# A hand-ordered decoder block on one core: the opening laid out anew, and a new order of pieces

## The chip, the cores and the metric

The kernel runs on one core of one Trainium2 chip. The metric is device time in microseconds (us) of one execution. The engines are PE (TensorE), DVE (VectorE), ACT (ScalarE), POOL (GpSimd) and SP (SyncE); SP and ACT issue the DMAs.

## The reference

Four batch rows of 512 tokens, 128 wide, with a context of 154 rows for each, pass four gated residual steps:

```python
x = x + tanh(g_xattn[0]) * L0_xattn(layernorm(x), ctx, mask, ...)   # 16 heads of 8, keys and values from ctx
x = x + tanh(g_ffn[0])   * L0_ffn(layernorm(x), ...)                # top-2 of 8 experts, and a shared one, 128 -> 512 -> 128
x = x + tanh(g_xattn[1]) * L1_xattn(ctx, ctx, layernorm(x), ...)    # 5 sampled positions for each query and head
x = x + tanh(g_ffn[1])   * L1_ffn(layernorm(x), ...)                # one of 8 linear layers, by logits and noise
```

The sampled attention interpolates between two neighbouring rows of projected keys and values; positions outside the context count as zero, biases included. All in float32.

## The kernel before

Every engine walks the same list of pieces, `ORDER`, written out by hand: a piece is a kind, a batch `b` and sometimes further numbers (`A3.0.1.2` is kind A3, batch 0, heads 4 to 7, unit 2). Each engine runs its own part of a piece, in the order of the list, and semaphores tie the parts together; within an engine nothing overtakes. The kinds:

- K projects the context to the keys of all batches (PE), adds the bias and splits the result into three bf16 parts `ks` (DVE); SP stores them to `scratch_k_parts`. V projects the values of the first attention. Both add their bias; V does so with one-row matmuls into the same accumulation, as T does.
- T.b.0 and T.b.1 build the main rows and the tail rows of batch b's table `TAB` for the sampled attention, keys and values at rows i and i+1. DVE copies each from PSUM into two f16 parts.
- S.0 to S.2 scale three experts' W1 each into two f16 parts, ACT then DVE, through two staging buffers `w1f`; S.2 loads into the first one again once S.0 is done.
- A0a is norm (DVE, with a power on POOL) and transposes; A0b is the query projection, its split into three bf16 parts `qs`, the mask's conversion, the store to `scratch_q_parts` and the reload of keys and queries by head (`KA`, `QA`: six DMAs each). A1.b.0 to 3 compute scores for the maxima: PE alternates with DVE's `nmax` over two PSUM buffers. A2 sends the maxima through memory. A3 computes scores again, exponentials on ACT, and A4a, A4b, A5a, A5b do values, denominators, output projection and the residual.
- W chooses the last linear layer (logs on ACT, selection on DVE). F0a to F0h are the second norm and the gate, F1.b.e.c a piece of expert e's up- and of expert e-1's down-projection, F2 the residual. G0a to G3d are the sampled attention (G0d, G0e: positions to memory and back as rows; G1.b.u: 20 gather units) and the last layer.

`sync` issues the constants (`ld_const`: consts, gates, logits, u, kmask), then context, weights and bias rows (`ld_ctx`), then the tables' weights, W8 and b8 (`ld_tab`), and then walks the list. `scalar` issues X of batch 0, Wq, bq and Wo, waits for these and for `ld_ctx`, and issues all the rest, the experts' weights among it, before its first piece. `gpsimd` clears or fills tiles first (`pre_pool` 1, 2, 3), then does one power for each of 16 norms. `vector` begins with logits and sequence lengths. `split_rows` on DVE splits bias rows into three bf16 rows, at lines 979 to 986; S.0 calls it (lines 1079, 1080).

PE's parts that the change touches are K at line 670, V at 677 and T at 689; SP's A0b at 402, ACT's loads at 485 to 504, POOL's fills at 459 to 475.

Of the kernel before, what the change touches and what calls it, by code (L numbers as in the profile page):

```python
# [39 lines left out]
LD_MOE = 6 + NE // 3  # L40
# [26 lines left out]
    F1.1.7.0 G2c.0.0 F1.1.7.1-3 F1.1.8.0 G2c.0.1-3 A3.2.0.0-4 A3.2.1.0-1 A4a.2.0 A3.2.1.2-3 A4b.2.0 A3.2.1.4
    G3a.0 G3b.0 A3.2.2.0-1 A4a.2.1 A3.2.2.2-3 A4b.2.1 A3.2.2.4 A3.2.3.0-1 A4a.2.2 A3.2.3.2 G3c.0 F1.1.8.1
    A3.2.3.3 A4b.2.2 A3.2.3.4 F1.1.8.2 G3d.0 A4a.2.3 A4b.2.3 A5a.2 F1.1.8.3 A5b.2 F1.1.9.0-3 F0a.2 F2.1 F0b.2
    F0c.2 F0g.2 F0h.2 F1.2.0.0-2 G0a.1 F1.2.0.3 F1.2.1.0 F0d.2 A0a.3 A0b.3 G0b.1 F1.2.1.1 G0c.1 G0d.1 G0e.1  # L70
    G1.1.0 F1.2.1.2 G1.1.1 F1.2.1.3 F1.2.2.0-2 G1.1.2-3 F1.2.2.3 G1.1.4-5 F0e.2 F1.2.3.0 G1.1.6-8 F1.2.3.1-3
    F1.2.4.0-1 G1.1.9 F1.2.4.2-3 G1.1.10-13 F1.2.5.0-1 G1.1.14 F1.2.5.2-3 F1.2.6.0 G1.1.15 F1.2.6.1
    G1.1.16-17 F1.2.6.2 G1.1.18-19 F1.2.6.3 F1.2.7.0-3 A1.3.0-3 A2.3 G2a.1 F1.2.8.0-3 G2b.1 G2c.1.0-1
    F1.2.9.0 G2c.1.2 A3.3.0.0-4 A3.3.1.0-1 A4a.3.0 A3.3.1.2-3 A4b.3.0 A3.3.1.4 A3.3.2.0-1 A4a.3.1 A3.3.2.2-3
    A4b.3.1 A3.3.2.4 A3.3.3.0-1 A4a.3.2 G2c.1.3 G3a.1 A3.3.3.2-3 A4b.3.2 A3.3.3.4 G3b.1 A4a.3.3 A4b.3.3 A5a.3
    G3c.1 G3d.1 A5b.3 F1.2.9.1-3 F0a.3 F2.2 F0b.3 F0c.3 G0a.2 G0b.2 F0g.3 F0h.3 G0c.2 F1.3.0.0-3 F1.3.1.0
# [1288 lines left out]
```

## Time and profile before

| | |
|---|---|
| median of 3 runs (lowest to highest) | 922.73 us (917.58 to 930.41) |
| profiled execution: its time, its span | 927.0 us, 925.0 us |
| PE busy, share of the span | 690.9 us, 75% |
| DVE, ACT, POOL busy | 472.1, 247.1, 29.2 us |
| mean granted clock | 0.838 |
| chain that ended last, by engine | PE 57%, DVE 14%, issue 13%, DMA 9%, ACT 5% |

The span runs from the first to the last instruction of the profiled execution. Busy time is that in which an engine executes, not that in which it waits. The granted clock is a share of 2.4 GHz. In the views below times are in us from the span's start, and in square brackets stands how long the engine had been idle before, and what released it.

### The profile page before, as it was taken

How to read it: one execution, taken by the hardware profiler on the slowest of the kernel's cores; microseconds unless marked ns; L12 is line 12 of the kernel's file. 1: busy time of each engine (PE TensorE's matmuls, PEld its weight loads, DVE VectorE, ACT ScalarE, POOL GpSimd, SP SyncE). 2: the span in 40 equal slices, each digit the busy share in tenths (PEclk: the TensorE clock that was granted, in tenths of full speed). 3: DMA queues.
4: the chain of work that ended last, by engine and by line, in shares of the span. 5: the costliest groups of instructions: out<-in, count | busy, mean ns of one | idle time of the engine just before them, and what ended most of it. 6: DMA issues, size and time to landing. Idle time of an engine off the chain costs nothing.

```text
span 925.0 us, 14753 instructions
## 1 busy us (share of the span) xinstructions
PE 690.9 (75%) x6132; PEld 456.0 (49%) x6132; DVE 472.1 (51%) x1124; ACT 247.1 (27%) x418; POOL 29.2 (3%) x42
## 2 busy tenths in 40 slices
PE   1679698798999857789995439999966999606532
PEld 0353233373527646673443238874353889505532
DVE  5436241544313653566726525656745345597584
ACT  0200132230344613130453213331613433211110
POOL 6000000000000000000000000000000000000000
PEclk9999996596799979795898858996976999857775
DMA  8640000021000048720000286500000556238610
GB/s 219 171 62 0 12 0 0 1 45 17 12 1 1 1 61 234 245 98 1 5 19 1 52 194 196 172 24 5 1 12 0 146 150 190 93 93 230 212 52 11
DMA packets 50577, 70.28 MB, mean 76 GB/s; under 512 B 10975, under 2 KB 38800, under 8 KB 50512
## 3 DMA queue, kind: packets, MB, share of 16 engines
q1 hardware_dynamic: 41020, 63.21, 25.4%
q10 hardware_dynamic: 9492, 6.14, 2.4%
q8 instruction: 48, 0.79, 0.4%
q14 instruction: 17, 0.14, 0.0%
HBM read 65.72 MB, written 3.62 MB: 75 GB/s over the span
## 4 chain that ended last, share of the span: by engine, by line
PE 57%; DVE 14%; issue 13%; DMA 9%; ACT 5%; SPq 1%; POOL 1%; POOLq 0%; DVEq 0%; ACTq 0%
PE DOWN L662 11%; PE UP L826 9%; PE RING L860 5%; PE RING L735 4%; PE RING L738 4%; PE RING L865 3%; DMA OHA<-scratch_positions 3%; PE MISC L627 2%; PE SUM L649 2%; PE MISC L636 2%; PE SUM L648 2%; PE RING L760 2%; PE RING L761 2%; DMA OHA<-scratch_q_parts 2%; DMA QAf<-scratch_q_parts 1%
## 5 line engine op out<-in xcount | busy, mean ns | idle before, releaser
L662 PEld LDWEIGHTS DOWN<-W,hT 128*128 128x128 f32 x1152 | 157.7, 201 | 23.0 <-ACT hT L583 3.1
L662 PE MATMUL DOWN<-W,hT 128*128 128x128 f32 x1152 | 158.9, 285 | 1.6 <-DVE acc L967 1.6
L583 ACT ACTIVATE hT<-UP,b 128x512 f32<-128x512 f32 x144 | 98.8, 689 | 171.9 <-PE UP L826 171.6
L826 PE MATMUL UP<-xnTf,W 128*128 128x512 f16 x432 | 127.1, 410 | 6.2 <-ACT hT L583 5.8
L860 PE MATMUL RING<-TAB,OHA 128*128 128x32 f16 x2560 | 78.2, 179 | 64.5 <-issue 37.6
L860 PEld LDWEIGHTS RING<-TAB,OHA 128*128 128x128 f16 x2560 | 74.7, 98 | 71.0 <-issue 40.9
L1113 DVE TENSOR_REDUCE nmax<-RING 128x3 f32<-128x462 f32 (+1 forms) x96 | 56.0, 586 | 40.1 <-PE RING L738 38.6
L609 ACT ACTIVATE GV<-RING 128x256 f32<-128x256 f32 x80 | 30.8, 385 | 167.2 <-PE RING L865 167.2
L951 DVE TENSOR_SCALAR OHA<-OHA,cst 128x2048 f16<-128x2048 bf16 x80 | 59.7, 748 | 19.0 <-DMA OHA<-scratch_positions 18.5
L826 PEld LDWEIGHTS UP<-xnTf,W 128*128 128x128 f16 x432 | 43.4, 105 | 37.9 <-ACT hT L583 10.5
L1246 DVE TENSOR_TENSOR prod<-RING,Qx 128x256 f32<-128x256 f32 x60 | 25.4, 424 | 68.0 <-ACT GV L609 67.9
L967 DVE SCALAR_TENSOR_TENSOR acc<-DOWN,W,acc 128x128 f32<-128x128 f32 x128 | 36.0, 345 | 44.9 <-PE DOWN L662 39.0
L548 ACT ACTIVATE PT<-RING 128x512 f32<-128x512 f32 x54 | 31.8, 601 | 90.9 <-PE RING L761 67.6
L865 PE MATMUL RING<-TAB,OHA 128*128 128x128 f16 x640 | 55.6, 238 | 0.0
L627 PE MATMUL MISC<-cst,xn 128*128 128x128 f32 x64 | 14.2, 361 | 40.6 <-DVE xn L912 39.7
L479 POOL TENSOR_TENSOR rstd<-ve,mhalf 128x4 f32<-128x4 f32 x16 | 16.1, 1007 | 885.3 <-DVE ve L909 885.3
L865 PEld LDWEIGHTS RING<-TAB,OHA 128*128 128x128 f16 x640 | 42.0, 106 | 0.0
L735 PE MATMUL RING<-mb,identb 128*128 128x462 bf16 (+1 forms) x72 | 36.2, 502 | 6.0 <-DVE nmax L1113 4.1
L1141 DVE RECIPROCAL rden<-MISC 128x16 f32<-128x16 f32 x16 | 4.1, 258 | 66.7 <-PE MISC L777 66.6
L738 PE MATMUL RING<-KA,QAf 48*128 48x154 bf16 x192 | 36.2, 312 | 0.0
L704 PE MATMUL MISC<-brow,wts 1*128 1x128 f32 x64 | 23.2, 459 | 14.4 <-DVE xn L1099 9.7
L627 PEld LDWEIGHTS MISC<-cst,xn 128*128 128x128 f32 x64 | 9.5, 183 | 44.9 <-DVE xn L912 29.0
(297 smaller groups left out, 843.2 us busy)
## 6 DMA issues: line engine op xcount, KB each, us to landing
OHA<-scratch_positions SPq DMA_DIRECT2D x80, 512.0 KB, 5.2
OHA<-scratch_positions SPq DMA_DIRECT2D x64, 160.0 KB, 5.0
hT<-in_w ACTq DMA_DIRECT2D x3, 768.0 KB, 7.0
W<-in_w ACTq DMA_DIRECT2D x3, 768.0 KB
QAf<-scratch_q_parts SPq DMA_DIRECT2D x18, 128.0 KB
...
```

Source lines behind the costliest of these rows:

```text
L548: act.activation(PTs[i % PS], RING[:, i % 2, :], ACT.Exp).then_inc(p_ready, 1)
L583: act.activation(hT[:, i % HS, :], UP[:, i % 2, :], ACT.Silu, bias=b1[:, e, c:c + 1], scale=1.0 / W1SCALE).then_inc(h_ready, 1)
L627: last = pe.transpose(MISC[0:width, t * 128:(t + 1) * 128], src[:, t, :], ident)
L662: last = pe.matmul(DOWN[:, n % 2, t * 128:(t + 1) * 128], hT[:, (k + c) % HS, t * 128:(t + 1) * 128], W2[:, e, c, :], start=(c == 0), stop ...
L735: pe.matmul(o, identb[:], mb[:, t, :].unsqueeze(1).broadcast_to((128, n, S2)), start=True, stop=False)
L738: last = pe.matmul(o[:, k, :], QA[0:QR, h, t * 128:(t + 1) * 128], KA[0:QR, h, :], start=False, stop=(k == n - 1))
L826: last = pe.matmul(UP[:, i % 2, :], W1[:, pw, e, c * 128:(c + 1) * 128], xnTf[:, b % 2, px], start=(n == 0), stop=(n == 2))
L860: pe.matmul(o[:, t, j, :], OHM[:, i % RINGS, j, t * 128:(t + 1) * 128], TAB[:, b, 0, part, quad * NQ + j, :], start=((j, t, part) == (0, 0 ...
L865: last = pe.matmul(o[:, t], OHR[:, (b * NQ + quad) % 2, n, t * 128:(t + 1) * 128], TAB[:, b, 1, part, quad * NQ:(quad + 1) * NQ, :], start ...
L951: dve.tensor_scalar(OHM[:, i % RINGS], JBM[:, i % RINGS], cst[:, C_K0:C_K0 + 1], None, ALU.is_equal).then_inc(oh_ready, 1)
L967: last = dve.scalar_tensor_tensor(out=acc[:, t, :], in0=o, scalar=W9[:, b % 2, t, e:e + 1], in1=acc[:, t, :], op0=ALU.mult, op1=ALU.add)
L1113: dve.tensor_reduce(nmax[:, t, h:h + n], RING[:, i % 2, 0:n * S2].rearrange("p (h k) -> p h k", h=n), AX.X, ALU.max, negate=True).then_inc ...
```

## The change

- SP loads consts alone (`ld_cst`), then context, Wk and bk (`ld_k`), then Wv and the bias rows, now on 128 partitions (`ld_ctx`). Gates, logits, u, kmask, W8 and b8 follow the query loads of batch 0 (`ld_const`), the tables' weights follow K.1 (`ld_tab`).
- K is cut: K.0 projects all keys and splits batch 0's, K.1 splits the rest. For batches 0 and 1 the keys are reloaded before the wait for the queries' store.
- ACT issues X, Wq and bq at the start; small weights after A0a.0, the experts' weights when batch 0's queries have landed.
- POOL does the first norm's power ahead of its fills, and fills a new tile `pickT`.
- V's bias is added by DVE as it copies. T's bias comes from bf16 rows (`b_kv1`, split by the new piece P.0) through `pick` or `pickT`, and keys and values are one 256-column product: 4 matmuls in place of 16.
- The logits and the lengths move from DVE's start into W.0. The output biases of S.0 move to P.0.
- `ORDER` is new throughout; both versions of its first lines stand below. In the rest, pieces of the same kinds stand in another interleaving.

```diff
 ORDER = """
-    K.0 A0a.0 V.0 S.0-1 A0b.0 T.0.0-1 T.2.0 A1.0.0-2 S.2 A1.0.3 A2.0 A3.0.0.0-4 T.3.0 A3.0.1.0-1 A4a.0.0
-    A3.0.1.2 T.1.1 A3.0.1.3 A4b.0.0 W.0 A3.0.1.4 A3.0.2.0-1 A4a.0.1 A3.0.2.2-3 A4b.0.1 A3.0.2.4 A3.0.3.0-1
-    A4a.0.2 A3.0.3.2-3 A4b.0.2 A3.0.3.4 T.1.0 A4a.0.3 A4b.0.3 A5a.0 A5b.0 F0a.0 F0b.0 F0c.0 F0g.0 T.3.1
-    F1.0.0.0-3 F0h.0 F0d.0 F1.0.1.0-1 A0a.1 F1.0.1.2 A0b.1 F1.0.1.3 T.2.1 F1.0.2.0-3 F0e.0 F1.0.3.0-3
+    K.0 A0a.0 A0b.0 K.1 P.0 V.0 A1.0.0-1 T.0.0 A1.0.2 T.1.1 S.0 T.0.1 S.1-2 A1.0.3 T.2.0 A2.0 A3.0.0.0-4
+    T.3.0 A3.0.1.0-1 A4a.0.0 A3.0.1.2-3 A4b.0.0 W.0 A3.0.1.4 A3.0.2.0-1 A4a.0.1 A3.0.2.2-3 A4b.0.1 A3.0.2.4
+    A3.0.3.0-1 A4a.0.2 A3.0.3.2-3 A4b.0.2 T.1.0 A3.0.3.4 A4a.0.3 A4b.0.3 A5a.0 A5b.0 F0a.0 F0b.0 F0c.0 F0g.0
+    T.3.1 F0h.0 F1.0.0.0-3 F1.0.1.0 F0d.0 F1.0.1.1 A0a.1 F1.0.1.2 A0b.1 F1.0.1.3 T.2.1 F1.0.2.0-3 F0e.0
...
-    F2.0 F1.1.0.0-3 F1.1.1.0-2 F0g.1 F1.1.1.3 G0a.0 F0h.1 F0d.1 F1.1.2.0 A0a.2 F1.1.2.1 A0b.2 G0b.0 G0c.0
-    G0d.0 F1.1.2.2-3 F0e.1 F1.1.3.0-3 F1.1.4.0-3 G0e.0 G1.0.0 F1.1.5.0 G1.0.1-10 F1.1.5.1 G1.0.11 F1.1.5.2
+    F1.0.8.0-3 F1.0.9.0-2 F0b.1 F0c.1 F1.0.9.3 F2.0 F1.1.0.0-3 F1.1.1.0-1 F0g.1 F1.1.1.2 G0a.0 F1.1.1.3 F0h.1
+    F0d.1 A0a.2 A0b.2 G0b.0 G0c.0 G0d.0 F1.1.2.0-3 F0e.1 F1.1.3.0-1 G0e.0 G1.0.0 F1.1.3.2 G1.0.1 F1.1.3.3
...
 SP
-            for dst, src in ((cst[:], consts), (gin[:], gates.partition_broadcast(128)),
...
+            sp.dma_start(cst[:], consts).then_inc(ld_cst, 16)
             sp.wait_ge(pre_pool, 1)
-            for dst, src in ((ctxP[:, :, 1:1 + S2], ctxT), (Wk, wk), (bcol[:, 1:2], bk_col), (Wv, wv),
-                             (brow[:], rows.partition_broadcast(RR))):
+            for dst, src in ((ctxP[:, :, 1:1 + S2], ctxT), (Wk, wk), (bcol[:, 1:2], bk_col)):
+                sp.dma_start(dst, src).then_inc(ld_k, 16)
+            for dst, src in ((Wv, wv), (brow[:], rows.partition_broadcast(128))):
                 sp.dma_start(dst, src).then_inc(ld_ctx, 16)
...
 SP, A0b
                     sp.wait_ge(qs_ready, b + 1)
                     sp.dma_start(dq[b].rearrange("s e q -> e s q"), qs[:]).then_inc(qs_out, 16)
+                    if not past[b]:
+                        sp.wait_ge(kparts_out, 16 if b == 0 else 32)
+                        sp.wait_ge(pre_pool, 2)
+                        load_keys()
                     sp.wait_ge(qs_out, 16 * (b + 1))
                     if past[b]:
...
+                    if b == 0:
+                        for dst, src in ((W8, w8.rearrange("o d e -> d o e")), (b8, b8_src.partition_broadcast(RR)),
+                                         (gin[:], gates.partition_broadcast(128)),
+                                         (lg[:, 0, :], logits.partition_broadcast(128)),
+                                         (lg[:, 1, :], u.partition_broadcast(128)),
+                                         (km, kmask.rearrange("b k -> (b k)").partition_broadcast(128))):
+                            sp.dma_start(dst, src).then_inc(ld_const, 16)
...
 POOL
+            inverse_root(0)
             for t, v in ((one_col, 1.0), (VH, 0.0), (VT, 0.0), (KA0, 1.0), (r1[32:33, :], 1.0), (W9, 1.0)):
                 step(pool.memset(t[:], v))
...
+            step(pool.memset(pickT[:], 0.0))
+            for p in range(0, RR, 32):
+                step(pool.memset(pickT[p:p + 1, 0, 1:128], 1.0))
+                for two in range(2):
+                    step(pool.memset(pickT[p:p + 1, 1 + two].rearrange("p (j k) -> p j k", j=4)[:, :, 0:KT + 1 - two], 1.0))
...
 ACT, load_rest, called in A0b of batch 0
+                for dst, src in ((Wo[:], wo), (Wr1[:], wr1), (br1[:], br1_col), (Wr2[0:32, :], wr2), (Wr2[32:33, :], br2),
+                                 (b1[:], b1_cols), (B2[:], b2)):
+                    act.dma_start(dst, src).then_inc(ld_moe, 16)
+                act.wait_ge(qa_in, 16 * len(SLOT_Q))
+                for e in range(0, NE, 3):
...
+                act.wait_ge(ld_const, 16 * 6)
+                act.activation(tg[:], gin[:], ACT.Tanh).then_inc(gate_ready, 1)
...
 PE, T
                     if i == 0:
-                        pe.wait_ge(ld_tab, 16 * 4)
+                        pe.wait_ge(ld_tab, 16 * 2)
+                        pe.wait_ge(pre_pool, 2)
+                        pe.wait_ge(bias_ready, 1)
                     take_misc(m)
...
+                    wkv = acc[:, 2:4].rearrange("p w e -> p (w e)")
+                    for two in range(2):
+                        o = MISC[:, two * 256:(two + 1) * 256]
...
+                        pe.matmul(o, valid, b_kv1, start=True, stop=False)
+                        last = pe.matmul(o, rws, wkv, start=False, stop=True)
...
 DVE
-            dve.wait_ge(ld_const, 16 * 5)
+            dve.wait_ge(ld_cst, 16)
...
+                elif kind == "P":
+
+                    dve.wait_ge(ld_ctx, 16 * 2)
+                    split_rows(bparts[:, 0:5 * 128], brow[0:RR, 1:6].rearrange("p a e -> p (a e)")).then_inc(bias_ready, 1)
```

## Rows read from the trace of the kernel before

**Rows 1.** Busy time by stretch; columns: length, busy us (instructions) of each engine, PEclk, DMA share, GB/s.
```profile
0.00:70.77 70.77, 34.37 (x91) 22.28 (x91) 33.19 (x84) 6.21 (x6) 14.11 (x27) 1.00 0.61 148
70.77:102.27 31.50, 22.62 (x89) 7.71 (x90) 17.80 (x37) 0.00 (x0) 0.00 (x0) 1.00 0.04 8
102.27:157.01 54.74, 51.09 (x156) 19.70 (x157) 14.80 (x49) 16.75 (x31) 0.00 (x0) 0.92 0.00 0
```

**Rows 2.** Timeline, PE: K's matmuls, and a pair of T's.
```profile
10.97 2.42 PE L674 MATMUL DOWN<-GV,acc 128*128 128x308 f32 x4 [10.97 <-DMA brow<-in_rows]
...
48.33 0.80 PE L705 MATMUL MISC<-acc,GV 128*128 128x128 f32 x2
```

**Rows 3.** The chain of waits, first batch: start, us, what.
```profile
50.36 2.52 DMA scratch_q_parts<-qs
56.90 13.82 DMA QAf<-scratch_q_parts
...
94.34 0.43 PE MISC L746
...
102.27 0.61 PE RING L760
```

**Rows 4.** Timeline, issues of ACT and SP, and ACT's first table load.
```profile
15.22 0.53 ACTq L497 DMA_DIRECT2D hT<-in_w  x1
...
32.02 1.28 ACT L504 ACT_TABLE_LOAD   x1 [32.02 <-issue]
...
52.90 2.13 SPq L414 DMA_DIRECT2D KA<-scratch_k_parts  x6
```

**Rows 5.** The chain of waits, batch 1: expert pieces, and the queries' reload.
```profile
185.62 0.65 PE UP L826 x3
186.27 0.89 PE DOWN L662 x8
...
201.99 14.20 DMA OHA<-scratch_q_parts
```

**Rows 6.** Timeline, POOL and DVE in the first 22 us.
```profile
2.86 0.12 POOL L469 MEMSET one_col<- 128x16 f32 x1
...
12.58 2.15 POOL L475 MEMSET OHA<- 51x2464 bf16 x1
12.58 2.17 DVE L936 TENSOR_SCALAR sgn<-sgn 128x4 f32<-128x4 f32 x1
...
15.54 0.98 DVE L1002 TENSOR_SCALAR GV<-DOWN,bcol 128x308 f32<-128x308 f32 x2
...
19.65 0.87 DVE L904 BATCH_NORM_STATS2 st<-X 128x6 f32<-128x128 f32 x4
...
21.22 1.01 POOL L479 TENSOR_TENSOR rstd<-ve,mhalf 128x4 f32<-128x4 f32 x1 [6.49 <-DVE ve L909]
```

**Rows 7.** DMA issues, first 120 us; the last number is us to landing.
```profile
bcol<-in_bk_col SPq DMA_DIRECT2D x1, 0.5 KB, 4.3
```

**Rows 8.** Timeline, S and T pieces on ACT and DVE.
```profile
40.04 0.39 ACTq L533 DMA_DIRECT2D hT<-in_w  x1
...
44.02 1.76 DVE L1073 SCALAR_TENSOR_TENSOR W<-hT,W 128x1536 f16<-128x1536 f32 x1
44.73 1.49 ACT L535 ACTIVATE W<-hT 128x1536 f16<-128x1536 f32 x1 [7.98 <-DMA hT<-in_w]
...
53.50 0.69 DVE L1037 CAST TAB<-MISC 128x512 f16<-128x512 f32 x1 [3.17 <-PE MISC L705]
...
60.93 1.19 DVE L1044 CAST TAB<-MISC 32x128 f16<-32x128 f32 x4 [6.00 <-PE MISC L705]
```

**Rows 9.** Timeline, PE: positions of batch 0, and its first gather unit.
```profile
338.09 1.08 PE L627 MATMUL MISC<-cst,pos 128*80 128x128 f32 x4 [6.77 <-DVE pos L1228]
...
359.14 0.95 PE L860 MATMUL RING<-TAB,OHA 128*128 128x32 f16 x32 [1.73 <-DVE OHA L951]
```

**Rows 10.** Busy time of batch 1's stretch from A3 to its last A4.
```profile
250.50:277.26 26.76, 24.54 (x107) 7.26 (x105) 2.77 (x10) 13.95 (x24) 0.00 (x0) 0.94 0.00 1
```

More of the change, by code:

```diff
@@ L39 @@
 HS = 8
-LD_MOE = 6 + NE // 3
+LD_MOE = 7 + NE // 3
 FB = 2
@@ L67 @@
[L67 to L76, printed above, removed]
@@ new lines @@
+    A3.2.0.0 G2c.0.2-3 A3.2.0.1-4 A3.2.1.0-1 A4a.2.0 A3.2.1.2-3 A4b.2.0 A3.2.1.4 A3.2.2.0-1 G3a.0 A4a.2.1
+    A3.2.2.2-3 G3b.0 A4b.2.1 A3.2.2.4 A3.2.3.0-1 G3c.0 F1.1.8.1-3 A4a.2.2 A3.2.3.2-3 A4b.2.2 A3.2.3.4 G3d.0
+    A4a.2.3 F1.1.9.0 A4b.2.3 F1.1.9.1-3 A5a.2 F2.1 A5b.2 F0a.2 F0b.2 F0c.2 F0g.2 F0h.2 F1.2.0.0-3 F1.2.1.0
+    G0a.1 F0d.2 F1.2.1.1-2 A0a.3 A0b.3 G0b.1 F1.2.1.3 F1.2.2.0 G0c.1 F1.2.2.1-3 G0d.1 G0e.1 G1.1.0 F0e.2
+    G1.1.1 F1.2.3.0 G1.1.2 F1.2.3.1 G1.1.3 F1.2.3.2 G1.1.4 F1.2.3.3 G1.1.5 F1.2.4.0 G1.1.6-7 F1.2.4.1-2
@@ new lines @@
+    G1.1.8-9 F1.2.4.3 G1.1.10 F1.2.5.0-3 G1.1.11-12 F1.2.6.0 G1.1.13-14 F1.2.6.1-2 G1.1.15-18 F1.2.6.3
+    F1.2.7.0 G1.1.19 A1.3.0-2 G2a.1 F1.2.7.1 A1.3.3 A2.3 G2b.1 F1.2.7.2-3 F1.2.8.0-3 A3.3.0.0-1 F1.2.9.0
+    A3.3.0.2 G2c.1.0 A3.3.0.3-4 A3.3.1.0-1 A4a.3.0 G2c.1.1-3 A3.3.1.2-3 A4b.3.0 A3.3.1.4 A3.3.2.0-1 G3a.1
+    G3b.1 A4a.3.1 A3.3.2.2-3 A4b.3.1 A3.3.2.4 A3.3.3.0-1 F1.2.9.1 G3c.1 A4a.3.2 A3.3.3.2 G3d.1 A3.3.3.3
+    A4b.3.2 F1.2.9.2-3 F2.2 A3.3.3.4 A4a.3.3 G0a.2 A4b.3.3 A5a.3 A5b.3 G0b.2 F0a.3 F0b.3 F0c.3 F0g.3 F0h.3
@@ new lines @@
+    F1.3.0.0 G0c.2 F1.3.0.1-3 F1.3.1.0-3 G0d.2 F1.3.2.0-1 F0d.3 F1.3.2.2-3 F0e.3 F1.3.3.0-1 G0e.2 F1.3.3.2-3
+    F1.3.4.0 G1.2.0 F1.3.4.1 G1.2.1-2 F1.3.4.2-3 F1.3.5.0 G1.2.3-4 F1.3.5.1 G1.2.5 F1.3.5.2-3 F1.3.6.0-2
+    G1.2.6-10 F1.3.6.3 F1.3.7.0-1 G1.2.11-12 F1.3.7.2-3 F1.3.8.0-3 F1.3.9.0 G1.2.13 F1.3.9.1 G1.2.14 F1.3.9.2
+    G1.2.15 F1.3.9.3 F2.3 G1.2.16 G0a.3 G1.2.17 G0b.3 G1.2.18 G0c.3 G1.2.19 G2a.2 G2b.2 G0d.3 G2c.2.0-3 G0e.3
+    G1.3.0-3 G3a.2 G1.3.4 G3b.2 G1.3.5-7 G3c.2 G1.3.8-9 G3d.2 G1.3.10-19 G2a.3 G2b.3 G2c.3.0-3 G3a.3 G3b.3
@@ L82 @@
+    G3c.3 G3d.3
 """
@@ L391, in _ @@
                 if kind == "K":
-                    sp.wait_ge(ks_ready, 1)
-                    sp.dma_start(dk.rearrange("s e k -> e s k"), ks).then_inc(kparts_out, 16)
+                    cols = slice(0, S2) if b == 0 else slice(S2, B * S2)
+                    sp.wait_ge(ks_ready, b + 1)
+                    sp.dma_start(dk.rearrange("s e k -> e s k")[:, :, cols], ks[:, :, cols]).then_inc(kparts_out, 16)
+                    if b:
+                        for dst, src in ((WkT, wkT), (WvT, wvT)):
+                            sp.dma_start(dst, src).then_inc(ld_tab, 16)
                 elif kind == "A0a":
@@ L459, in _, with inverse_root @@
             pool.memset(GVf[:, 1024:1672], 0.0).then_inc(pre_pool, 1)
-            step(pool.memset(vrow, 0.0))
-            step(pool.memset(vrow[:, 1:1 + S2], 1.0))
             step(pool.memset(mhalf[:], -0.5))
-            step(pool.memset(ones[:], 1.0))
-            for w in range(2):
-                last = pool.tensor_copy(vrowR[:, w], vrow[:, R0 + w:R0 + w + 32].unsqueeze(1).broadcast_to((1, 4, 32)))
-            last.then_inc(pre_pool, 1)
-            pool.wait_ge(pre_pool, 2)
+            def inverse_root(n):
+                pool.wait_ge(var_ready, n + 1)
+                pool.tensor_tensor(rstd[:], ve[:], mhalf[:], ALU.pow).then_inc(rstd_ready, 1)
+            inverse_root(0)
             for t, v in ((one_col, 1.0), (VH, 0.0), (VT, 0.0), (KA0, 1.0), (r1[32:33, :], 1.0), (W9, 1.0)):
@@ L669, in _ @@
                 m = misc_at[piece]
-                if kind == "K":
-                    pe.wait_ge(ld_ctx, 16 * 5)
+                if kind == "K" and b == 0:
+                    pe.wait_ge(ld_k, 16 * 3)
                     for i in range(2):
@@ L677, in _ @@
                 elif kind == "V":
-                    pe.wait_ge(pre_pool, 2)
+                    pe.wait_ge(ld_ctx, 16 * 2)
                     pe.wait_ge(cr_ready, 1)
                     for n in range(B):
-                        for c, (rws, valid) in enumerate((
-                                (ctxP[:, n, 1:1 + KM], ones[:]),
-                                (ctxR[:, n, 1].rearrange("p s k -> p (s k)"), vrowR[:, 1].rearrange("p s k -> p (s k)")))):
-                            o = UP[:, n // 2, (n % 2 * 2 + c) * 128:(n % 2 * 2 + c + 1) * 128]
-                            pe.matmul(o, valid, brow[0:1, 0, :], start=True, stop=False)
-                            last = pe.matmul(o, rws, Wv, start=False, stop=True)
+                        for c, rws in enumerate((ctxP[:, n, 1:1 + KM], ctxR[:, n, 1].rearrange("p s k -> p (s k)"))):
+                            last = pe.matmul(UP[:, n // 2, (n % 2 * 2 + c) * 128:(n % 2 * 2 + c + 1) * 128], rws, Wv,
+                                             start=True, stop=True)
                     last.then_inc(v_ready, 1)
```

167 lines of the change are left out of this document (76 added, 91 removed).

## The prediction

> **What bounds the kernel now.** I read the busy table by stretch first, cut where the first batch changes its work [rows 1]. The reader is to see that the opening, up to the first score matmul at 70.77, has PE busy for 34.4 of 70.8 us, and that no other engine is near full either: it is a chain of waits. In the next two stretches PE is at 72% and 93%. The granted clock reads 1.00 there, but the durations don't bear that out: K's matmuls stream 308 columns in 0.60 us each [rows 2], which is the 1.2 GHz level, so I price PE work in the opening at that level.
>
> The chain of waits comes second [rows 3]: the opening ends with the store of the split queries, at 50.36, and their reload into 48 partitions, which lands after 13.82 us. From the first key issue at 52.90 [rows 4] to the first score matmul are 17.9 us, and no order of loads shortens that: the second batch, with little other traffic, still needs 14.20 for the same reload [rows 5]. So what counts in the opening is when the queries are ready and when SP may issue those loads. Last, I read the timeline for what stood ahead of the queries: a K piece that waited for the tenth load of SP's queue (10.97) [rows 2], constants on DVE until 15.5 [rows 6], V's matmuls, and on DVE two splits of W1 and the bias splits.
>
> **The change, part by part.** I work in the profiled execution's time, 927.0 us for a span of 925.0; the median of the runs is 922.73, so results are scaled by 0.9954 at the end.
>
> *First stage, to A1.0.0.* K now needs the first three loads behind the constants. One took 4.3 us from issue [rows 7], and three issues follow the first memset, which gives about 7.0 (6 to 8.5) in place of 10.97. From K's first matmul to the power on POOL were 10.25 us [rows 2, 6]. DVE came 2.1 of them late, because it was still in its constants (K's matmuls end at 13.39, the bias add begins at 15.54); the split after it, until the norm at 19.65, falls to a quarter of its columns, which I put at 1.6 saved. So the power runs from 13.5 to 14.5. V, the W1 splits, the logits and lengths no longer precede the queries.
>
> Moved with it is POOL's fill. It took 11.9 us, from 2.86 to the end of the last memset at 14.73 [rows 6], and it lay beside loads. Now it starts behind the power and is longer by pickT's ten memsets, 2.7 us (an estimate from 2.15 us for 2464 columns and 0.12 for a tiny one): it ends at 29.1. SP queues the key loads, and behind them the query loads, on its end (pre_pool 2). The other path to the same issue, norm, q matmul, splits and 2.5 us of store, I put at 27 to 32, so POOL decides by little. Beside the fill run the norm's scaling, the mask scaling and the query casts on DVE. What that costs is seen in the old constants [rows 6]: a DVE operation on 128x4 took 2.17 us and ended with POOL's memset. The Trainium skill's SBUF — State Buffer, section "Who interferes with whom", says that a DVE copy, cast or scalar operation in a two-port mode and a GpSimd operation lock each other out for a whole instruction, whichever came first; the trace agrees on the DVE side (the 2.17 above). By that rule POOL too would wait, for some 1.1 us of norm and 2 us of casts and scaling, and the fill would end at 32, 1.4 us later than I sum below. By the rows, where only DVE is seen to wait, it costs POOL between nothing and those 3 us; I take the middle, 1.5. Key issue then at 30.6 (28 to 33), first score matmul at 30.6 + 17.9 = 48.5: **-22.3**. V (now 16 matmul instructions, 5.8 us), K.1 and P.0 lie in the 18 us of reload. If that cover went they would cost PE 5.8 and DVE about 8.
>
> *Second stage, A1.0.0 to A3.0.0.0,* was 31.5. It now holds four table pieces and all three S pieces, of which before only S.2 stood here. A table piece took eight pairs of 0.72, 5.8 us [rows 2]; with one 256-column weight pair it has four f32 instructions of about 0.5 (308 columns took 0.60) and two bf16 ones of half that: 2.5, saving 3.3. On DVE it still takes twice 0.69 for the main rows or twice 1.19 for the tails [rows 8], and an S piece 1.76. PE and DVE alternate, since scores need DVE's maxima to free two buffers. Going down the order, from A1.0.0: two A1 pieces 11.2 (22.6 of PE for four), T.0.0 2.5, A1.0.2 with T.0.0's copies ahead of its maxima 5.8, T.1.1 2.5 and its copies 2.4, S.0 1.8: 26.2. S.2 then waits for its reload of W1, issued when S.0 is done: 4.7 from issue to the scaling on ACT (40.04 to 44.73), 1.5 for that, 1.8 on DVE: 34.2; T.0.1 and S.1 fit into it. The rest of A1.0.3 4.4, T.2.0 with its copies 3.9, and A2's way through memory, 7.9 as before (94.34 to 102.27) [rows 3]: 50.4, or **+18.9**. Bounds: PE's work and A2 alone 40.5; 56 if ACT comes late to S.0. ACT issues the expert weights only when the queries have landed; the same issues held it from 15.22 to 32.02, 16.8 us [rows 4], and with Tanh's table (1.28) and S.0's scaling that makes about 20 to 22, against 24.4 when DVE wants S.0: hidden, with 3 us to spare.
>
> *Third stage, A3.0 to A5a.0,* was 54.7, PE-bound. T.1.1 is gone (-5.8, and 1.7 of open wait for its copies), T.3.0 saves 3.3, T.1.0 about 2.0 (it ran partly at the upper clock). W.0 now brings logits and lengths with it: ACT's logarithms wait for DVE, with two table loads of 1.28 before the next exponential, of which PE can cover two units; I charge 3 (0 to 5). **-9.8**.
>
> *Fourth, to the experts:* T.3.1 saves 3.3; 0.5 comes back, since the gate's chain on DVE is now less covered: **-2.8**. *Second batch:* the keys are issued before the wait for the store, so the 2.1 us of their issue leave the path to A1.1.0: **-2.1**; T.2.1's 1.8 saved lie under the same reload and count nothing.
>
> *The rest of the order.* An expert piece is worth 0.65 + 0.89 = 1.5 us of PE [rows 5]. Three of them now cover the 6.8 us wait for positions of batch 1 that stands open for batch 0 [rows 9] (-4.6), and G0a.2 and G0b.2 move into the norm of batch 3 (-3). Against that, A5a.2 to F0c.2 run with no expert piece between (+4.5), A2.2 is covered by three instead of five (+3). From G0d.0 to G1.0.0 are 21.1 us of load [rows 9]; ten expert pieces covered it, now six, +6.2, but nine more lie inside G1.0, whose own units wait for loads: I take back 7.6. Net **-1.5**, bounds -12 to +12.
>
> Sum: -22.3 + 18.9 - 9.8 - 2.8 - 2.1 - 1.5 = -19.6; 927.0 - 19.6 = 907.4, times 0.9954: **903 us**. The four stages of the opening give 16 together: most of what the first score gains is paid back in the second.
>
> **The rivals.** *A, the upper clock earlier.* Batch 1's stage from A3 to the last A4 took 26.8 us with PE at 0.94 granted [rows 10] where batch 0 took 54.7 with three table pieces. With denser table pieces PE may reach 2.4 GHz near the start of A3.0. Then the third stage is some 30 in place of 45: 888. Against it: the first batch rose only late (0.92 mean, and the low level's durations for most of it), and the scores ahead of it still stream 48 rows. *B, loads collide.* WkT and WvT are issued behind the queries and six small loads on SP's queue, and ACT releases 3.8 MB at the same moment. SP's 1.7 MB and as much of ACT's, at the 245 GB/s of the issues before (4.1 MB by the shapes in 16.8 us [rows 4]), land 12 us after A1.0.0, when T.0.0 wants them at 11; I charge nothing for that. At half the rate PE stands 13 more: 916. The Trainium skill's DMA: Bandwidth & Descriptors, section "Queues, rings and completion order", says that each engine takes a ring's descriptors in order and goes round between rings by packets; that is this rival's mechanism, and the reload's even pace [rows 3, 5] neither shows nor denies it. *C, the new order fills better* than I give it: PE is idle 234 us of the span, 49 of them in the three stretches [rows 1]; 12 of the other 185 gone gives 891. *D, it fills worse:* the covers named above without what I took back, +17: 920. *E, slower:* ACT stands in order behind its own weight issues. If they take longer than the 20 us of cover, S.0, S.2, A1.0.3 and A3.0 move with them, one for one. From 40 us on the gain is gone, at 60 the time is 943. For it: single issues of this group already blocked ACT for several us. Against: 16.8 in all, with SP loading beside. *F, the table pieces don't shrink* (a 256-column f32 pair costs as two of 128, with its weights): four pieces of the opening's critical part give 8 back, 911; K's row speaks against it.
>
> **How the numbers follow.** My forecast 0.40 (own range 894 to 912; 0.24 of it under 904.3), A 0.14, B 0.17, C 0.13, D 0.08, F 0.03, E 0.05. A measurement of this kernel tells 2% from no change, 904.3 to 941.2. Faster: 0.24 + 0.14 + 0.13 = 0.51; slower by over 2% only the far end of E, 0.03; the rest, 0.46, within. The range leaves out E and half of A: 885 to 920.
>
> **What the profile would show.** First score matmul at 48.5 (45 to 52), the key loads issued right after POOL's last memset; DVE operations of 1 to 2 us beside it; a table piece of 2.5 us; A3.0.0.0 near 99; A5a.0 near 144; the first expert piece near 162 in place of 178.4. The prediction is wrong if DVE or ACT, not PE, holds A1.0.2 to A2 for another 10 us, if A3.0 runs at 2.4 GHz from its start, or if G1.0 and G1.1 begin with waits of over 20 us.

## The result, and the profile after

The changed kernel takes 901.73 us (median of 4 runs, 897.78 to 904.01) against 921.13 for the kernel before in the same comparison (4 runs, 917.58 to 930.41): a ratio of 0.9735, with an interval from 0.9691 to 0.9779. A second comparison of the same two kernels gave 898.35 against 926.39, and 0.9712 [0.9671, 0.9753]. The ratios leave out executions in a slower state of the chip and the medians do not, and that of the first comparison is not the quotient of its two medians, which is 0.979. So the gain is 24 to 27 us by the ratios, 19 and 28 by the medians; 20 was forecast (922.73 to 903). The profiled execution shown below is the fastest of its four (897.78 us, span 896.0) and that of before was a long one (927.0), so the two traces lie 29 us apart; I read stages from them, not the total.

The busy table of the changed kernel, cut at the same pieces as [rows 1] and carried on to the experts (A1.0.0, A3.0.0.0, A5a.0, F1.0.0.0); columns as there:

```profile
0.00:47.91 47.91, 9.33 (x26) 5.88 (x27) 24.60 (x59) 1.88 (x2) 16.53 (x32) 0.92 0.46 85
47.91:97.95 50.04, 31.48 (x113) 12.82 (x115) 29.92 (x64) 4.43 (x4) 0.00 (x0) 0.50 0.47 135
97.95:139.05 41.10, 33.18 (x119) 9.86 (x120) 15.23 (x53) 16.73 (x31) 0.00 (x0) 0.75 0.00 1
139.05:155.43 16.38, 8.90 (x33) 5.55 (x34) 6.70 (x27) 2.05 (x4) 1.02 (x1) 0.61 0.00 0
155.43:896.00 740.57, 569.00 (x5737) 394.83 (x5743) 399.54 (x929) 221.93 (x377) 14.11 (x14) 0.82 0.30 80
```

The first score is 22.9 us sooner (47.91 for 70.77); the second stage, with four table pieces and three W1 splits in it, takes 50.0 us for 31.5 and gives 18.5 back. Then come two stages that are shorter although they compute the same attention, the first of them with two table pieces in place of three: 41.1 for 54.7 and 16.4 for 21.4. The experts start 23.0 us sooner, and the rest is 6 us shorter. One thing shifts the second and third figure a little: A3.0.0.0 begins with a mask product (`RING<-mbM,identb`), and in the traces of all runs but the kernel before its record is missing. The place given for A3.0.0.0 is then that of the next product, which follows 0.54 us later in the kernel before. Among the other runs this cancels; against the kernel before, the second stage is some 0.5 us shorter, and the third as much longer, than the tables say.

The timeline of the changed kernel's opening, all engines; it answers to [rows 2, 4, 6]:

```profile
6.18 2.42 PE L691 MATMUL DOWN<-GV,acc 128*128 128x308 f32 x4 [6.18 <-DMA bcol<-in_bk_col]
...
12.71 1.01 POOL L476 TENSOR_TENSOR rstd<-ve,mhalf 128x4 f32<-128x4 f32 x1 [11.30 <-DVE ve L927]
13.67 0.11 POOL L480 MEMSET one_col<- 128x16 f32 x1
...
22.77 0.39 SPq L410 DMA_DIRECT2D scratch_q_parts<-qs  x1
...
27.52 2.55 DVE L988 CAST bparts<-brow 32x640 bf16<-32x640 f32 x1
27.58 2.15 POOL L491 MEMSET OHA<- 51x2464 bf16 x1
29.82 2.12 SPq L406 DMA_DIRECT2D KA<-scratch_k_parts  x6
30.09 0.48 DVE L989 CAST bparts<-brow 32x640 bf16<-32x640 f32 x1
...
31.99 2.15 SPq L421 DMA_DIRECT2D QAf<-scratch_q_parts  x6
```

The reader is to see one line wait for another: the store of the queries is issued at 22.77, but SP issues the keys at 29.82, right behind POOL's last memset (it ends at 29.73), and the queries behind them. On the same lines stands what POOL's fill costs DVE: a cast of 32x640 takes 2.55 us beside the memset and 0.48 without it (the two lines are two casts of one shape; in e4, below, where no memset runs then, the first takes 0.48 as well).

The same timeline in the second stage: the first table piece, what holds DVE, and the way to A3:

```profile
47.91 0.56 PE L750 MATMUL RING<-mb,identb 128*128 128x462 bf16 x1 [10.87 <-DMA QAf<-scratch_q_parts]
...
58.94 0.39 PE L719 MATMUL MISC<-bparts,pickT 96*128 96x256 bf16 x1
59.12 1.06 PE L720 MATMUL MISC<-acc,GV 128*128 128x256 f32 x2
59.98 0.42 PE L719 MATMUL MISC<-bparts,pick 96*128 96x256 bf16 x1
60.19 1.06 PE L720 MATMUL MISC<-acc,GV 128*128 128x256 f32 x2
61.04 0.59 PE L750 MATMUL RING<-mb,identb 128*128 128x462 bf16 x1
...
71.76 1.76 DVE L1101 SCALAR_TENSOR_TENSOR W<-hT,W 128x1536 f16<-128x1536 f32 x1
73.55 0.39 ACTq L547 DMA_DIRECT2D hT<-in_w  x1
...
78.10 1.48 ACT L549 ACTIVATE W<-hT 128x1536 f16<-128x1536 f32 x1 [7.90 <-DMA hT<-in_w]
79.61 1.76 DVE L1101 SCALAR_TENSOR_TENSOR W<-hT,W 128x1536 f16<-128x1536 f32 x1 [0.55 <-ACT W L549]
...
82.10 0.56 PE L750 MATMUL RING<-mb,identb 128*128 128x462 bf16 x1 [6.13 <-DVE nmax L1140]
...
89.54 0.39 PE L761 MATMUL MISC<-cst,nmax 128*64 128x128 f32 x1 [1.60 <-DVE TAB L1053]
...
97.95 0.60 PE L776 MATMUL RING<-QAf,KA 51*128 51x512 bf16 x1 [8.02 <-DMA QAf<-scratch_max_parts]
```

A table piece is six instructions (two of the four products count double, being f32) and takes 2.10 us (58.94 to 61.04), where sixteen took 5.8 [rows 2]. Behind S.0 (71.76) W1's reload, ACT's scaling and DVE's last split follow one another until 81.4, and A1.0.3, which needs DVE's maxima, stands on PE for 6.1 us of that.

### The profile page after: what moved, and what is told of

Its sections match the earlier page's. It is cut to its first block, busy times and chain, and to the rows that moved or that the text cites. A ratio compares the mean times of both kernels' runs of the same rounds, so it can differ in the third digit from the quotient of the medians.

```text
span 896.0 us, 14572 instructions
## 1 busy us (share of the span) xinstructions
PE 651.9 (73%) x6026; PEld 428.9 (48%) x6036; DVE 476.0 (53%) x1131; ACT 247.0 (28%) x418; POOL 31.7 (4%) x47
## 4 chain that ended last, share of the span: by engine, by line
PE 56%; issue 13%; DVE 13%; DMA 8%; ACT 6%; POOL 3%; SPq 1%; POOLq 0%; ACTq 0%; DVEq 0%
PE DOWN L679 12%; PE UP L842 8%; PE RING L878 5%; PE RING L750 5%; PE RING L753 4%; PE RING L883 3%; PE MISC L644 2%; PE MISC L653 2%; PE SUM L666 2%; PE SUM L665 2%; DMA OHA<-scratch_q_parts 2%; PE RING L776 2%; DMA QAf<-scratch_q_parts 2%; PE RING L775 2%; DMA OHA<-scratch_positions 1%
## 5 line engine op out<-in xcount | busy, mean ns | idle before, releaser
L842 PEld LDWEIGHTS UP<-xnTf,W 128*128 128x128 f16 x432 | 42.7, 104 | 39.8 <-ACT hT L600 13.6
L476 POOL TENSOR_TENSOR rstd<-ve,mhalf 128x4 f32<-128x4 f32 x16 | 16.1, 1009 | 853.5 <-DVE ve L927 853.5
L883 PEld LDWEIGHTS RING<-TAB,OHA 128*128 128x128 f16 x640 | 41.1, 105 | 0.1
L776 PE MATMUL RING<-QAf,KA 51*128 51x512 bf16 x48 | 20.9, 436 | 10.5 <-DMA QAf<-scratch_max_parts 9.4
```

What stands on the lines that cost most here:

```text
L776: last = pe.matmul(o, KA[:, h, 0:KM], QA[:, h, :], start=False, stop=True)
L842: last = pe.matmul(UP[:, i % 2, :], W1[:, pw, e, c * 128:(c + 1) * 128], xnTf[:, b % 2, px], start=(n == 0), stop=(n == 2))
L883: last = pe.matmul(o[:, t], OHR[:, (b * NQ + quad) % 2, n, t * 128:(t + 1) * 128], TAB[:, b, 1, part, quad * NQ:(quad + 1) * NQ, :], start ...
```

## The experiments

Ten kernels ran, each against the kernel before on the same chip. Times are medians, ratios are to the kernel before; a place such as "A3.0.0.0 at 93.4" is the start of that piece's first matmul on PE in the profiled execution. The second profile of the changed kernel (after_again) has A3.0.0.0 and F1.0.0.0 1.9 us sooner than the first (0.4 of it at the first score; most of the rest because PE's scores of 462 columns took 0.37 in place of 0.56 us from 63 to 64 and the shorter ones behind them fell likewise, so that S.0 began 1.7 us sooner), so a shift of 2 us there, and of 3 to 6 far behind, is no evidence. The first comparison holds the changed kernel alone, the second e1, e2, e3 and the changed kernel again, the third e4, e5, e7 and e8, the last e6 and e9; in the last three the kernel before had medians of 926.39, 925.95 and 927.55, so across them I compare ratios, and one hundredth of a ratio is 9.3 us.

| kernel | us | ratio [95%] | A1.0.0 | A3.0.0.0 | A5a.0 | F1.0.0.0 |
|---|---|---|---|---|---|---|
| before, profiled | 927.0 | 1 | 70.77 | 102.27 | 157.01 | 178.41 |
| changed | 901.73 | 0.9735 [0.9691, 0.9779] | 47.91 | 97.95 | 139.05 | 155.43 |
| changed, again | 898.35 | 0.9712 [0.9671, 0.9753] | 47.47 | 96.07 | 137.12 | 153.50 |
| e1, old order behind T.3.1 | 903.34 | 0.9743 [0.9681, 0.9804] | 47.71 | 97.93 | 139.01 | 155.38 |
| e2, before with the new order behind T.3.1 | 923.16 | 0.9973 [0.9937, 1.0009] | 71.23 | 103.04 | 155.12 | 176.51 |
| e3, table pieces of 16 | 924.70 | 0.9978 [0.9947, 1.0009] | 48.59 | 111.42 | 162.05 | 183.44 |
| e4, long fills first | 898.74 | 0.9728 [0.9682, 0.9774] | 44.62 | 93.93 | 135.37 | 152.47 |
| e5, S.1-2 behind A2.0 | 894.84 | 0.9669 [0.9614, 0.9723] | 47.57 | 93.40 | 132.12 | 148.50 |
| e6, weights not held | 904.02 | 0.9764 [0.9727, 0.9802] | 54.40 | 103.69 | 142.77 | 159.15 |
| e7, e4 and e5 and W.0 moved | 885.26 | 0.9591 [0.9545, 0.9637] | 44.59 | 89.78 | 123.85 | 140.22 |
| e8, before with new table pieces | 906.32 | 0.9804 [0.9754, 0.9853] | 71.58 | 103.55 | 143.16 | 159.53 |
| e9, e7 with the old order behind T.3.1 | 889.41 | 0.9602 [0.9562, 0.9641] | 44.89 | 89.57 | 123.62 | 140.00 |

**The order behind the opening: e1, e2 and the changed kernel again.** e1 is the changed kernel with the order of before from the piece behind T.3.1 on; e2 is the kernel before with the new order from there on.

```diff
 ORDER, e1
-    T.3.1 F0h.0 F1.0.0.0-3 F1.0.1.0 F0d.0 F1.0.1.1 A0a.1 F1.0.1.2 A0b.1 F1.0.1.3 T.2.1 F1.0.2.0-3 F0e.0
...
+    F1.0.0.0-3 F0h.0 F0d.0 F1.0.1.0-1 A0a.1 F1.0.1.2 A0b.1 F1.0.1.3 T.2.1 F1.0.2.0-3 F0e.0 F1.0.3.0-3 F1.0.4.0-1
...
```

> The changed kernel, but from T.3.1 on the pieces stand in the old order. My theory: the opening carries the gain and little of it is lost or won behind it. First score matmul at 48, first expert piece near 155.5, as in the changed kernel, and a time of 903 to 908, 1 to 5 us above the changed kernel. Rival, that the new order behind the opening carries most of the gain: 913 or more.

> The kernel before, with the new order from T.3.1 on and nothing else changed. My theory: the first expert piece stays near 178 and the time falls by 1 to 5 us, to 916 to 920. Rival, that the new order carries most of the gain: 908 or less. If the two parts only work together, both this run and the one with the old tail stay above 912.

> The changed kernel once more, beside the others on the same chip: 898 to 904, first score matmul at 47.9, A3.0.0.0 at 98 and the first expert piece at 155 within 1.5 us each. It shows how far the landmarks move from one execution to the next.

By the ratios e1 is 0.0031 above the changed kernel of the same comparison and e2 0.0027 below the kernel before, 2.5 to 3 us each (the medians of e1 and the changed kernel lie 5 us apart, 903.34 and 898.35). So the new order behind the opening is worth about 3 us, some tenth of the gain; the intervals don't exclude zero.

**Table pieces back to sixteen matmuls: e3.** The changed kernel with T as before: one-row bias products, 128 columns at a time.

```diff
 PE, T
-                    wkv = acc[:, 2:4].rearrange("p w e -> p (w e)")
-                    for two in range(2):
-                        o = MISC[:, two * 256:(two + 1) * 256]
...
-                        pe.matmul(o, valid, b_kv1, start=True, stop=False)
-                        last = pe.matmul(o, rws, wkv, start=False, stop=True)
+                    for kv, w in enumerate((WkT, WvT)):
+                        for two in range(2):
...
+                            pe.matmul(o, valid, brow2[0:1, kv, :], start=True, stop=False)
+                            last = pe.matmul(o, rws, w[:], start=False, stop=True)
```

> The changed kernel with the table pieces as before: 128 columns, keys and values apart, one-row f32 bias matmuls, 16 instructions in place of 6. My theory, PE-bound table pieces: a piece takes 5.8 us in place of 2.3, of which the one beside the W1 splits is hidden; A3.0.0.0 comes 8 to 11 us later, the first expert piece 15 to 19 later, the time is 914 to 921. Rival, that DVE and the W1 splits hold the second stage anyway: below 909.

924.70: the whole gain is gone, 26 us, more than the 16 to 23 that I had expected. The busy table of e3 by the same four stages:

```profile
48.59:111.42 62.83, 45.66 (x153) 23.62 (x155) 29.84 (x64) 4.43 (x4) 0.00 (x0) 1.00 0.38 108
111.42:162.05 50.63, 42.60 (x139) 15.49 (x140) 15.23 (x53) 16.63 (x31) 0.00 (x0) 0.82 0.00 1
162.05:183.44 21.39, 13.91 (x43) 9.33 (x44) 7.91 (x33) 2.26 (x5) 1.02 (x1) 0.50 0.00 1
```

Four pieces make the second stage 12.8 us longer, two the third 9.5, one the fourth 5.0. The new layout without the cheap pieces starts the experts at 183.4, later than the kernel before did: what the first score gains is more than paid back behind it.

**The table pieces alone: e8.** The kernel before, its order and loads untouched, with keys and values in one 256-column product and the bias rows as bf16 parts (split among S.0's bias rows, `pickT` filled among POOL's old fills).

```diff
 DVE
-split_rows(bparts[:, 0:3 * 128], brow[:, 3:6].rearrange("p a e -> p (a e)"))
+split_rows(bparts[:, 0:5 * 128], brow[:, 1:6].rearrange("p a e -> p (a e)"))
 PE, T
+                        pe.wait_ge(pre_pool, 3)
+                        pe.wait_ge(bias_ready, 1)
...
+                        pe.matmul(o, valid, b_kv1, start=True, stop=False)
+                        last = pe.matmul(o, rws, wkv, start=False, stop=True)
```

> The kernel before with the table pieces alone changed (256 columns, bf16 bias rows). My theory: of the seven pieces ahead of the experts three lie under the query reload and give nothing, four stand on the path and give 3.7 each; first score stays near 71, first expert piece comes at 163 to 165 in place of 178, the time is 908 to 914. Rival, that the cheap pieces carry the change and its order nothing: 904 or less. Second rival, that they pay only in the new order: 918 or more.

906.32, 19.6 us under the kernel before (925.95 in that comparison; 18 by the ratio), where I had expected 908 to 914. The experts start at 159.53, 18.9 us sooner, which is 4 to 5 more than I had put down. Its stages:

```profile
0.00:71.58 71.58, 23.75 (x60) 14.00 (x61) 32.98 (x84) 6.20 (x6) 16.17 (x36) 1.00 0.60 146
71.58:103.55 31.97, 22.61 (x89) 7.83 (x91) 17.79 (x36) 0.00 (x0) 0.00 (x0) 1.00 0.04 9
103.55:143.16 39.61, 34.65 (x124) 10.63 (x125) 14.80 (x49) 16.73 (x31) 0.00 (x0) 0.91 0.00 1
143.16:159.53 16.37, 8.91 (x34) 5.55 (x34) 6.69 (x27) 2.05 (x4) 1.01 (x1) 0.71 0.00 1
```

PE is busy for 10.6 us less before the first score (23.75 for 34.37), and yet the first score comes no sooner: there the pieces lay beside the reload. All the gain stands in the third and fourth stage, 15.1 and 5.0 us.

**What decides the reload, and what the loads take from it: e4 and e6.** e4 moves the long memsets ahead of the first norm's power; e6 takes away ACT's wait for the landed queries.

```diff
 e4: POOL
+            for t, v in ((VH, 0.0), (VT, 0.0), (KA0, 1.0)):
+                step(pool.memset(t[:], v))
+            for n in range(B):
+                step(pool.memset(TAB[:, n, 1].rearrange("p a h c -> p (a h c)"), 0.0))
+            step(pool.memset(KA1, 1.0))
             inverse_root(0)
...
 e6: ACT, load_rest
-                act.wait_ge(qa_in, 16 * len(SLOT_Q))
```

> The changed kernel with POOL's long fills (VH, VT, KA0, the tables' tails, KA1) ahead of the first norm's power, in the 11 us that POOL waits there; the short ones stay behind it. My theory, POOL's last fill decides when the query reload may be issued: queries issue when their store has landed, near 25.5 in place of 32.0, first score matmul at 41 to 43 in place of 47.9, and the 5 to 6 us reach the end: 892 to 895. Rival, that the fills delay DVE's key split and norm by as much as they free: first score at 46 or later, 897 to 901. Second rival, that the gain is lost behind the first score, because ACT and SP hand out the other loads no earlier: first score near 42, A3.0.0.0 still near 97.

> The changed kernel without ACT's wait for the landed queries: the experts' weights (3.8 MB) are issued from about 17 us on, beside the store of the queries and the loads of keys and queries. Theory (loads collide): the transfers share the DMA engines, so the store, the key and query loads or the tables' weights land later; first score matmul at 51 to 60 in place of 47.9, A3.0.0.0 as much later, time 901 to 908. Rival (the hold is not needed): the queues go round by packets and small loads pass; first score within 1 us of 47.9, ACT is free of its issues 20 us sooner, S.0 is not late anyway, so the time stays within 3 us of 898 to 902. A third: S.0's scaling on ACT, and with it S.2's reload, did wait for ACT's issues (they ended at 67.2, S.0 is wanted at 71.8); then A3.0.0.0 comes up to 4 us sooner.

e4's timeline, POOL, DVE and SP:

```profile
9.76 1.37 DVE L1016 CAST hT<-GV 128x154 bf16<-128x154 f32 x1
...
13.94 1.01 POOL L476 TENSOR_TENSOR rstd<-ve,mhalf 128x4 f32<-128x4 f32 x1 [2.90 <-DVE ve L930]
...
23.90 0.39 SPq L410 DMA_DIRECT2D scratch_q_parts<-qs  x1
...
24.40 2.39 SPq L406 DMA_DIRECT2D KA<-scratch_k_parts  x6
...
26.94 2.10 SPq L421 DMA_DIRECT2D QAf<-scratch_q_parts  x6
```

The queries are issued 5.0 us sooner (26.94 for 31.99), the first score comes 3.3 sooner: POOL's fill had decided the issue, and behind it the store now does. From the queries' issue to the first score are 17.7 us in place of 15.9; why is not shown (the keys are issued just ahead of the queries in both). DVE paid 1.1 us beside the fills (the cast at 9.76 takes 1.37, and 0.24 in the changed kernel). At the experts 1 to 3 us of it are left (152.47 for 153.50 and 155.43), and nothing in the time (0.9728 for 0.9712), where I had expected 892 to 895. In the profile they go, at the latest, between G1.2.0 and F1.3.9.3. That stretch took 59.6 us in e4 at a granted clock of 0.94, and 54.1 and 57.4 at 1.00 and 0.97 in two executions of the changed kernel; whether the gain is lost there or drowned in that spread stays open.

In e6 the weights start 28 us sooner. The busy table from 22.00 to the first score, here of e6:

```profile
22.00:54.40 32.40, 3.76 (x17) 3.50 (x17) 12.99 (x30) 0.00 (x0) 7.34 (x8) 0.79 1.02 222
```

SP's issues of the queries in e6, from its timeline:

```profile
32.16 4.94 SPq L421 DMA_DIRECT2D QAf<-scratch_q_parts  x6
```

The busy table of the changed kernel, whose queries are issued at 31.99:

```profile
22.00:47.91 25.91, 3.75 (x16) 3.49 (x17) 12.97 (x30) 0.00 (x0) 7.33 (x8) 0.85 0.60 93
```

With all DMA engines taken (a busy share of 1.02 against 0.60) the first score, which waits for these six loads, comes 6.5 us later. Of this 5.7 are left at A3.0.0.0 and 3.7 at the experts (7.6 and 5.7 against the second profile), and 3 to 5 in the time (0.9764 for 0.9735 and 0.9712), which the intervals don't set apart. So the queues do take from one another, and by the profile the wait that the change adds is worth keeping. This agrees with the Trainium skill's DMA: Bandwidth & Descriptors, section "Queues, rings and completion order", by which an engine goes round between rings: the small loads are slowed by the weights, not shut out. S.0 gained nothing from the early weights (DVE begins it 23.1 us after the first score, 23.9 in the changed kernel, and from there to A3.0.0.0 are 26.2 in both), which settles the third theory: ACT's issues were hidden.

**What stands on the path behind the first score: e5, e7 and e9.** e5 moves S.1 and S.2 behind A2.0, where DVE waits for memory anyway; e7 does this, moves W.0 there as well and has e4's fills; e9 is e7 with the order of before behind T.3.1.

```diff
 ORDER, e7
-    K.0 A0a.0 A0b.0 K.1 P.0 V.0 A1.0.0-1 T.0.0 A1.0.2 T.1.1 S.0 T.0.1 S.1-2 A1.0.3 T.2.0 A2.0 A3.0.0.0-4
-    T.3.0 A3.0.1.0-1 A4a.0.0 A3.0.1.2-3 A4b.0.0 W.0 A3.0.1.4 A3.0.2.0-1 A4a.0.1 A3.0.2.2-3 A4b.0.1 A3.0.2.4
+    K.0 A0a.0 A0b.0 K.1 P.0 V.0 A1.0.0-1 T.0.0 A1.0.2 T.1.1 S.0 T.0.1 A1.0.3 T.2.0 A2.0 S.1-2 W.0 A3.0.0.0-4
+    T.3.0 A3.0.1.0-1 A4a.0.0 A3.0.1.2-3 A4b.0.0 A3.0.1.4 A3.0.2.0-1 A4a.0.1 A3.0.2.2-3 A4b.0.1 A3.0.2.4
```

> The changed kernel with S.1 and S.2 moved from before A1.0.3 to behind A2.0, where DVE waits for the maxima to come back. My theory, the second stage pays for them because DVE works in order: A2.0 comes 4 us earlier, A3.0.0.0 4 earlier (94 in place of 98), the time is 894 to 897. Rival, that A1.0.3 waits for something else, or that the S pieces now hold up the first exponentials on ACT: A3.0.0.0 within 1.5 us of 98, 897 to 901.

> Long fills first, S.1, S.2 and W.0 behind A2.0. My theory, the three waits stand one behind another on the path and add: first score near 42, A3.0.0.0 near 88, the wait of 4 us at A3.0.2.1 gone, first expert piece near 142, 884 to 889. Rival, that what is gained in the opening is taken up later by transfers that don't move (expert weights, second batch): 892 or more.

> The kernel with fills ahead of the power and S.1, S.2 and W.0 behind A2.0 (885.3), but from T.3.1 on in the order of the kernel before. If the new order behind the opening is worth what it was worth on the changed kernel (903.3 against 898.4, 5 us), the time is 890, and the stretch from G1.2.0 to the last expert piece takes 47 us while the stretches ahead of it are longer. Rival (the new order loses late what the opening gains, since that last stretch takes 59.5 us in it and 46.7 in the old one): the old order keeps the whole 15 us that the experts start sooner than in the changed kernel, 878 to 882.

e5 brings A3.0.0.0 4.5 us forward and the experts 6.9 (2.7 and 5.0 against the changed kernel's second profile); its ratio is 0.004 lower, 4 us, within what the intervals leave open. e7 is clear: 885.26, with 0.9591 [0.9545, 0.9637] some 11 us under the changed kernel at its better measurement (0.9712 [0.9671, 0.9753]) and 38 under the kernel before, and the best of all. Its stages:

```profile
0.00:44.59 44.59, 9.14 (x26) 5.78 (x26) 21.66 (x59) 1.88 (x2) 15.35 (x32) 0.93 0.55 92
44.59:89.78 45.19, 30.08 (x114) 12.56 (x115) 31.62 (x71) 6.04 (x8) 0.00 (x0) 0.54 0.53 148
89.78:123.85 34.07, 29.31 (x118) 9.27 (x119) 13.30 (x47) 15.02 (x28) 0.00 (x0) 0.86 0.00 1
```

Each of the three stages is shorter than in the changed kernel, by 3.3, 4.9 and 7.0 us. In the third PE's idle time falls by 3.2 us, since W.0's logarithms no longer stand between two exponentials (4.24 us of waiting in the changed kernel), and its busy time by 3.9, with more of the stage at the upper clock.

e9 asked whether the new order gives back late what the opening gains: in it the stretch from G1.2.0 to the last expert piece takes 46.7 us, and 59.5 in e7. It does not. e9 takes 889.41, not less than e7 (0.9602 for 0.9591, 1 to 4 us more); the old order only does the same pieces sooner. My rival (878 to 882, or 0.9525 at most) lies outside e9's interval.

## Why the prediction was right

The forecast was 903 us, with the range 885 to 920; the medians of both comparisons lie inside. That 903 lies within 5 us of both is in part luck: the sum took 19.6 us off the profiled time, and the profiled execution lost 29.0 (of a long execution of the kernel before and a short one of the changed kernel; 24 to 27 by the ratios). Step by step, in the times of the profiled executions:

| step | forecast | measured |
|---|---|---|
| first stage, to A1.0.0 | -22.3 | -22.9 |
| second, to A3.0.0.0 | +18.9 | +18.5 |
| third, to A5a.0 | -9.8 | -13.6 |
| fourth, to F1.0.0.0 | -2.8 | -5.0 |
| second batch, to A1.1.0 | -2.1 | -1.6 |
| rest of the order | -1.5 | -4.4 |
| sum | -19.6 | -29.0 |

With A3.0.0.0's missing record put in, the second and third step measure +18.0 and -13.1.

*First stage.* K came at 6.18 (7.0 forecast), the power at 12.71 (13.5), POOL's fill ended at 29.73, the keys were issued at 29.82 (30.6), and from there to the first score were 18.1 us (17.9). "POOL decides by little" was right in kind: e4 shows that it decided, by 5.0 us at the issue and 3.3 at the first score. For DVE and POOL holding each other I had taken 1.5 us of POOL's time; the fills take 16.1 us in the changed kernel (13.67 to 29.73) and 14.8 in e4, where DVE has less to do beside them. That is 1.2 us, and on DVE's side the rows are plain (2.55 for 0.48). This agrees with the rule in the Trainium skill's SBUF — State Buffer, section "Who interferes with whom", cited ahead, by which each side waits; the full 3 us that I had worked out as its far end did not come.

*Second stage.* Here the reasons held piece by piece: S.2 done 33.5 us after the first score (34.2 forecast), S.1 and T.0.1 inside its reload, A2's way through memory 8.4, or 7.9 with the missing record (7.9). ACT had S.0's part ready at 68.8 (its scalings begin at 67.36 and take 1.47 each), 2.9 us before DVE began with it at 71.76; I had said 3 to spare. So rival E (ACT behind its own issues) did not decide. e5 confirms the stage's account from the other side: with S.2's wait out of the way, 4.5 us go (2.7 against the second profile).

*Third stage: the term that was too small.* Two sums were off. A table piece fell by 3.7 us, not 3.3, because I priced its products by K's row: four f32 instructions of 0.5 and two bf16 of half that, where the rows show 0.43 and 0.2 from start to start. And I had left PE at the low clock; it rose sooner. The timeline of the stage's scores, first of the kernel before, then of the changed one:

```profile
136.80 0.63 PE L760 MATMUL RING<-mbM,identb 128*128 128x512 bf16 x1
137.36 0.53 PE L761 MATMUL RING<-QAf,KA 51*128 51x512 bf16 x1
137.82 0.39 PE L760 MATMUL RING<-mbM,identb 128*128 128x512 bf16 x1
```

```profile
111.39 0.60 PE L776 MATMUL RING<-QAf,KA 51*128 51x512 bf16 x1
111.93 0.44 PE L775 MATMUL RING<-mbM,identb 128*128 128x512 bf16 x1
112.30 0.39 PE L776 MATMUL RING<-QAf,KA 51*128 51x512 bf16 x1
...
118.80 0.61 PE L775 MATMUL RING<-mbM,identb 128*128 128x512 bf16 x1 [4.24 <-ACT PT L565]
```

The same 512 columns fall from 0.61 to 0.39 us 35 us into the stage in the kernel before, and 14 us into it in the changed one; e8, with the old layout, has 0.38 at 116.2, 13 us in. Either half of the change brings it: e8 has the short pieces in the old layout, and e3, with the long pieces in the new order, reaches 0.39 us 16 us into the stage. PE's busy time in the stage falls by 17.9 us. T.1.1 (5.65), T.3.0 (5.65 to 2.1) and T.1.0 (4.4 to about 1.2) account for some 12.4; about 5 are left for the clock (a little less, since records of two of sixteen products are missing after). PE's idle time rises from 3.7 to 7.9, and W.0's wait is 4.24 of that; I had charged 3 and taken 1.7 off for T.1.1's copies, and e7 removes W.0's wait. So rival A (the upper clock earlier) came in part: 14 us into the stage and not at its start, hence a third of its price. Against A I had set that the scores ahead of the stage stream 48 rows; in the second profile of the changed kernel those very scores ran at 0.37 us for a while, so that was no argument. What it is in both that raises the clock stays open; that it fell back to 0.61 us after the 4.24 us wait is on the last line.

*Fourth stage.* T.3.1 takes 2.11 us for 5.64 (-3.5), and the output projection now runs at the upper clock, its two groups 0.66 and 1.05 us for 1.11 and 1.92; to the second norm that is -1.5. The 0.5 us that I gave back for a less covered gate did not come.

*The rest.* The wait for positions of batch 1 went from 6.76 to 2.15, the 4.6 that I had worked out; G1.0.0 waits 5.02 us for its load in place of 1.73, +3.3 where I had put +6.2 ahead of what I took back. Neither G1.0 nor G1.1 begins with over 20 us of waiting (5.0 and 16.5). The net by e1, e2 and e9 is 1 to 4 us; 1.5 was the forecast.

*The other rivals.* B (loads collide): the mechanism is real, e6 shows its price at 6.5 us of the reload, but it needs the weights beside the queries, and the change holds them back. In the changed kernel T.0.0 followed A1.0.1 with no gap at 58.94, so the tables' weights were in time. F (pieces that don't shrink) has its far end in e3, where the f32 bias products are back too, and there it costs everything; I gave it 8 us, counting only four pieces at half size. C and D were both small: the order fills a little better.

What I had not seen is how the parts depend on each other. The layout and the new order without them give nothing (e3, 0.9978), the pieces alone give 18 to 20 us (e8), and with the pieces in place the layout and the new order give another 6 to 9 (0.9804 against 0.9735 and 0.9712; which parts of the layout carry these, no run separates). My sum had the layout's payback in the second stage right, but it listed the table pieces as one term among others, where they carry most of the gain.
